# Row-by-row fetches, a new prologue and ramps in PSUM in a four-layer graph network kernel

## The diff under test

The prologue no longer has VectorE count the edges of 49 target windows and 25 source windows one window at a time. ScalarE counts the source windows with 24 Sign activations that sum over the row. The target windows' ends come from a sample of every 128th record, compared with all windows in one operation. The tables of overlapping records, RECX and RECY, are gone; records are gathered from rows of 128. `x` is loaded later in SyncE's queue, and 10 of the 25 pad scatters are issued before the record gathers.

In both gathered sum passes and in the last pass, 28 tiles each, and in the mean pass 14, are not gathered by GpSimd. Two tiles of every 56 (in the mean pass one) are fetched by SyncE and ScalarE, each with 128 DMAs of one row of 512 bytes, whose address comes from a register loaded from a table of offsets; each of the two engines has two buffers for this. The offsets are worked out in the prologue and stored in PLD.

In the global softmax and in the attention, the ramp that VectorE compares with the keys is a float32 copy in PSUM in place of IOTA or IOTAB in SBUF. Small products of the softmax that were in that bank share another one, single-buffered.

```diff
+FETCH_EVERY = 56
...
+        IOTAP, IOTAG = PS[7][:, 0:WN], PS[3][:, 0:WD]
...
+        FE = FETCH_EVERY
+        SP_TILES, ACT_TILES, SP_TYPED, ACT_LATE = range(FE - 3, NT0, FE), range(FE - 1, NT0, FE), range(FE - 3, NTL, FE), range(FE - 1, NTL, FE)
+        FETCH = {SUM0 + 1: (SP_TILES, ACT_TILES), SUM0 + 2: (SP_TILES, ACT_TILES), MEAN: (range(0), ACT_LATE), TYPED: (SP_TYPED, ACT_LATE)}
...
+        def fetch(e, k, tiles, table):
+
+            regs, flat = [], table.rearrange("n d -> (n d)").bitcast(U8)
+            for i, t in enumerate(tiles):
+                s, _, place = fetched(k, t)
+                row, col = divmod(place_row(k, t), NTB)
+                if i >= 2:
+                    e.wait_ge(s_mm, fours_before[k] + tiles[i - 2] // 4 + 1)
+                for r in range(128):
+                    if r % 16 == 0:
+                        for g in regs:
+                            e.free_register(g)
+                        regs[:] = [e.alloc_register(f"f{k}_{t}_{r + j}") for j in range(16)]
+                        e.load(regs, WTAB[1 + row:2 + row, col * 128 + r:col * 128 + r + 16], bass_reorder=False)
+                    b = e.snap(regs[r % 16], donate=True, min_val=0, max_val=512 * (table.shape[0] - 1))
+                    e.dma_start(place[r:r + 1, :].bitcast(U8), flat[bass.ds(b, 512)].rearrange("(a b) -> a b", a=1)).then_inc(s, 16)
...
-            wk, wi = rs(0), slotb(3)
-            msk = [slotb(1, F32), slotb(2, F32)]
+            wi = slotb(3)
             v.memset(work2, 1.0).then_inc(prep.sem, prep.one())
-            v.wait_ge(s_types, 16)
-            v.tensor_scalar(wi, slot(3), 0.0, None, ALU.not_equal).then_inc(prep.sem, prep.one())
+            for b in range(1, NW):
+                v.memset(EDGE[:, b - 1:b], 0.5 - b).then_inc(prep.sem, prep.one())
+            v.wait_ge(s_src, 16)
+            v.tensor_scalar(wi, slot(0), 8, None, ALU.arith_shift_right).then_inc(prep.sem, prep.one())
+            own_done(prep)
+            v.tensor_copy(SRCW, wi).then_inc(prep.sem, prep.one("src_windows"))
...
-            tot1, st1, cum1, steps = (ST[:, 64 * k:64 * k + ND] for k in range(4))
-            v.tensor_scalar(wi, slot(1), 7, None, ALU.arith_shift_right).then_inc(prep.sem, prep.one())
-            own_done(prep)
-            v.tensor_copy(wk, wi).then_inc(prep.sem, prep.one())
-            v.memset(cnt1, 0.0).then_inc(prep.sem, prep.one())
-            for b in range(ND):
-                v.wait_ge(prep.sem, prep.n)
-                v.tensor_scalar(msk[0], wk, float(b), None, ALU.is_equal, ALU.add,
-                                accum_out=cnt1[0:EP, b:b + 1]).then_inc(prep.sem, prep.one())
-            prep.at["cnt1"] = prep.n
...
-            for b in range(NW):
-                v.wait_ge(prep.sem, prep.n)
-                v.tensor_scalar(rs(1 + b % 2), wk, float(b), None, ALU.is_equal, ALU.add,
-                                accum_out=bn[0:EP, b:b + 1]).then_inc(prep.sem, prep.one())
-            prep.at["windows"] = prep.n
-            v.wait_ge(s_prep_t, 3)
-            v.tensor_copy(bt, PS[1][:, 0:NW]).then_inc(prep.sem, prep.one())
+            v.memset(over[:, 0:1], float(E)).then_inc(prep.sem, prep.one())
+            v.memset(over[:, NW:NW + 1], 0.0).then_inc(prep.sem, prep.one())
+            v.wait_ge(s_prep_t, 2)
+            v.tensor_scalar(over[:, 1:NW], PS[1][:, 0:NW - 1], 0.5, 0.5 * E, ALU.mult, ALU.add).then_inc(prep.sem, prep.one())
+            own_done(prep)
+            v.tensor_tensor(bt, over[:, 0:NW], over[:, 1:NW + 1], ALU.subtract).then_inc(prep.sem, prep.one())
...
+            sampi, sampf = SMP, ST[0:112, 408:415]
+            v.wait_ge(s_smp, 16)
+            v.tensor_scalar(sampi, sampi, 21, None, ALU.arith_shift_right).then_inc(prep.sem, prep.one())
+            own_done(prep)
+            v.tensor_copy(sampf, sampi).then_inc(prep.sem, prep.one())
+            own_done(prep)
+            hit = ringf[0:112, 0:ND * NTB].rearrange("p (b c) -> p b c", c=NTB)
+            v.tensor_tensor(hit, IOTA[0:112, 0:ND].unsqueeze(2).to_broadcast([112, ND, NTB]),
+                            sampf.unsqueeze(1).to_broadcast([112, ND, NTB]), ALU.is_ge).then_inc(prep.sem, prep.one())
+            own_done(prep)
+            v.tensor_reduce(below[0:112, :], hit, AX_X, ALU.add).then_inc(prep.sem, prep.one("below"))
+            v.wait_ge(s_prep_t, 3)
+            v.tensor_tensor(cum1[:, 0:ND - 1], PS[2][:, 0:ND - 1], IOTA[:, 1:ND], ALU.add).then_inc(prep.sem, prep.one())
...
+            v.tensor_copy(IOTAP, IOTA[:, :]).then_inc(misc.sem, misc.one("iota"))
...
-                v.scalar_tensor_tensor(out=junk[:, t % 2, :], in0=IOTA[:, :], scalar=KEY0[:, t:t + 1],
+                v.scalar_tensor_tensor(out=junk[:, t % 2, :], in0=IOTAP, scalar=KEY0[:, t:t + 1],
...
-                    v.tensor_tensor((OHB, OHT)[a // 4 % 2][:, 0:b - a, :], IOTAB[:, :].unsqueeze(1).to_broadcast([128, b - a, WN]),
+                    v.tensor_tensor((OHB, OHT)[a // 4 % 2][:, 0:b - a, :], IOTAP.unsqueeze(1).to_broadcast([128, b - a, WN]),
...
+            v.tensor_copy(IOTAG, IOTA[:, 0:WD]).then_inc(pre1.sem, pre1.one())
...
-                    v.tensor_tensor(OBR[:, t % 52:t % 52 + 4, :], IOTAB[:, 0:WD].unsqueeze(1).to_broadcast([128, 4, WD]),
+                    v.tensor_tensor(OBR[:, t % 52:t % 52 + 4, :], IOTAG.unsqueeze(1).to_broadcast([128, 4, WD]),
...
+                    if t in fetched_in(i):
+                        s_fetched, count, rows = fetched(i, t)
+                        t_.wait_ge(s_fetched, count)
...
+            a_.wait_ge(prep.sem, prep.at["src_windows"])
+            for b in range(1, NW):
+                if b > 2:
+                    a_.wait_ge(s_over, b - 2)
+                a_.activation(JUNKW[b % 2], SRCW, ACT.Sign, bias=EDGE[0:EP, b - 1:b], accum_out=OVER[0:EP, b - 1:b]).then_inc(s_over, 1)
...
+                if layer < 2:
+                    a_.wait_ge(s_pld, 80)
+                    a_.wait_ge(s_tab, TAB_PUT[f"h{layer + 1}"])
+                    fetch(a_, SUM0 + layer + 1, ACT_TILES, TAB[layer + 1])
...
+            def pads(w0, w1):
+                for w in range(w0, w1):
+                    p.indirect_dma_start(ROWD, bass.IndirectOffsetOnAxis(ap=PADP[:, w:w + 1], axis=0), PADROW, None).then_inc(
+                        s_padput, 16)
+
+            p.wait_ge(prep.sem, prep.at["padp"])
+            p.wait_ge(s_fill, 16)
+            pads(0, PADS_FIRST)
             p.wait_ge(prep.sem, prep.at["tb"])
             for b in range(NTB):
-                p.indirect_dma_start(RRI[:, b, :], None, RECX,
+                p.indirect_dma_start(RRI[:, b, :], None, REC1R,
                                      bass.IndirectOffsetOnAxis(ap=SI[:, 44 + b:45 + b], axis=0)).then_inc(s_rr, 16)
-            p.wait_ge(s_recy, 16)
             for b in range(NTB):
-                p.indirect_dma_start(RTI[:, b, :], None, RECY,
+                p.indirect_dma_start(RTI[:, b, :], None, REC2R,
                                      bass.IndirectOffsetOnAxis(ap=SI[:, 44 + b:45 + b], axis=0)).then_inc(s_rt, 16)
-            p.wait_ge(prep.sem, prep.at["padp"])
-            p.wait_ge(s_fill, 16)
-            for w in range(NW):
-                p.indirect_dma_start(ROWD, bass.IndirectOffsetOnAxis(ap=PADP[:, w:w + 1], axis=0), PADROW, None).then_inc(s_padput, 16)
+            pads(PADS_FIRST, NW)
...
                         p.wait_ge(s_mm, base4 + (t - SLOTS) // 4 + 1)
-                    p.indirect_dma_start(GD[:, t % SLOTS, :], None, table,
-                                         bass.IndirectOffsetOnAxis(ap=idx[:, t:t + 1], axis=0)).then_inc(s_ring[t // 4 % 12], 16)
+                    if t not in fetched_in(i):
+                        p.indirect_dma_start(GD[:, t % SLOTS, :], None, table, bass.IndirectOffsetOnAxis(ap=idx[:, t:t + 1], axis=0)
+                                             ).then_inc(s_ring[t // 4 % 12], 16)
...
-            s_.dma_start(RECX, bass.AP(REC1.tensor, 0, [[16, E // 16 + 1], [1, 128]])).then_inc(s_recx, 16)
-            s_.dma_start(RECY, bass.AP(REC2.tensor, 0, [[16, E // 16 + 1], [1, 128]])).then_inc(s_recy, 16)
+            s_.dma_start(SMP, REC1.rearrange("(p c l) o -> p c (l o)", c=NTB, l=128)[:, :, 127],
+                          allow_slow_non_contiguous=True).then_inc(s_smp, 16)
...
+                s_.wait_ge(s_tab, TAB_PUT[f"h{layer + 1}"])
+                fetch(s_, SUM0 + layer + 1, SP_TILES, TAB[layer + 1])
```

More of the change, by code:

```diff
@@ L9 @@
 BF16 = mybir.dt.bfloat16
+U8 = mybir.dt.uint8
 I32 = mybir.dt.int32
@@ L29 @@
 LAST = E - 128
+ROWS_E = 784
+PADS_FIRST = 10
 DUMP = NT0 * 128
@@ L164, in program @@
         s_ring = [sem(f"rows_land{i}") for i in range(12)]
-        s_quad = [sem(f"ordered_land{i}") for i in range(8)]
+        s_quad = [sem(f"rows_in{i}") for i in range(8)]
         s_oh, s_mm, s_ad = sem("onehots"), sem("summed"), sem("added")
@@ L220, in program @@
         BUFS = [RECA, RECB]
```

(133 more changed lines are left out.)

90 lines of the change are left out of this document (36 added, 54 removed).

## What the kernel has to compute

```python
h = relu(layernorm(x)); x = x + L0(h)   # three times tanh((segment_sum(relw[type200] * h[dst], src) + h) @ W),
                                        # then a softmax over all edges and one weighted segment_sum to src
h = relu(layernorm(x)); x = x + L1(h)   # 8 heads of attention: softmax over the edges of each dst, h[src] weighted
h = relu(layernorm(x)); x = x + L2(h)   # mean over the edges of each dst of nei_W h[src] + edge_W edge_attr
h = relu(layernorm(x)); x = x + L3(h)   # segment_sum to dst of h[src] through one of two matrices, by edge_type_2
```

## Baseline

| | |
|---|---|
| median of three runs | 8414.17 us (8405.2 to 8419.44) |
| the profiled execution | 8404.53 us, span 8402.8 us |
| GpSimd (POOL) | 6133.9 us busy, 73% |
| VectorE (DVE) | 5524.2 us busy, 66% |
| TensorE (PE) | 4863.3 us busy, 58%, mean granted clock 0.682 |
| ScalarE (ACT) | 1307.1 us busy, 16% |
| the chain that ended last | POOL 48%, issue 19%, PE 16%, DVE 10%, DMA 5% |

### Its profile

How to read it: one execution, slowest core, us unless ns; L and a number is a source line. 1 busy time by engine, 2 the same in 40 slices (tenths; PEclk the granted TensorE clock), 3 DMA queues, 4 the chain that set the end, 5 groups by cost and what they waited for, 6 DMA issues and landing times.

```text
span 8402.8 us, 83291 instructions
## 1 busy us (share of the span) xinstructions
PE 4863.3 (58%) x18373; PEld 3672.0 (44%) x18373; DVE 5524.2 (66%) x18601; ACT 1307.1 (16%) x3858; POOL 6133.9 (73%) x6205
## 2 busy tenths in 40 slices
PE   1444449955556556565666657777756666644444
PEld 1333337734334344343333335555545555633333
DVE  7755548866665666658888877777775555644444
ACT  1222227700000000013333321111120000100000
POOL 3777779877776777767777747777747777477776
PEclk9666659977777777776766765555557777855555
DMA  4222225511112111121111122222223333322212
GB/s 107 83 77 77 79 70 144 134 53 53 53 53 61 53 53 53 53 61 48 49 48 48 48 59 77 77 74 76 74 70 106 106 106 106 94 53 53 53 53 63
DMA packets 497194, 599.44 MB, mean 71 GB/s; under 512 B 116565, under 2 KB 387717, under 8 KB 496680
## 3 DMA queue, kind: packets, MB, share of 16 engines
q0 software_dynamic: 184928, 385.91, 17.8%
q1 hardware_dynamic: 308748, 206.79, 8.8%
q10 hardware_dynamic: 3020, 1.36, 0.1%
HBM read 505.75 MB, written 94.66 MB: 71 GB/s over the span
## 4 chain that ended last, share of the span: by engine, by line
POOL 48%; issue 19%; PE 16%; DVE 10%; DMA 5%; ACT 1%; DVEq 1%; POOLq 0%; SPq 0%; ACTq 0%
POOL RING L2075 22%; PE PS L1535 10%; POOL RING L2088 9%; POOL ROWD L2058 8%; POOL RING L2097 5%; PE PS L1532 3%; DMA RING<-TAB,IDX 3%; POOL RC L2097 3%; DVE RB L884 1%; DVE HN L882 1%; DMA ROWD<-RB,IDX 1%; DVE RC L518 1%; PE PS L1606 0%; DVE OH L870 0%; PE PS L1557 0%
## 5 line engine op out<-in xcount | busy, mean ns | idle before, releaser
L1535 PE MATMUL PS<-RB,RING 128*128 128x256 f32 x4836 | 1535.5, 479 | 912.0 <-DMA RING<-TAB,IDX 831.1
L2075 POOL DMA_INDIRECT RING<-TAB,IDX x1612 | 1532.8, 951 | 549.7 <-issue 460.1
L1535 PEld LDWEIGHTS PS<-RB,RING 128*128 128x128 f32 x4836 | 1105.7, 239 | 1341.5 <-issue 703.3
L884 DVE TENSOR_TENSOR RA<-RA,PS 128x256 f32 x1612 | 665.0, 413 | 680.5 <-PE PS L1535 658.8
L2088 POOL DMA_INDIRECT RING<-TABQ,IDX x806 | 896.7, 1113 | 276.5 <-issue 242.5
L2075 POOL DMA_INDIRECT RING<-TABN,IDX x830 | 785.1, 946 | 350.6 <-issue 239.9
L2058 POOL DMA_INDIRECT ROWD<-RB,IDX x830 | 835.5, 1007 | 265.4 <-issue 243.1
L2075 POOL DMA_INDIRECT RING<-TABM,IDX x830 | 785.0, 946 | 332.1 <-issue 252.6
L884 DVE TENSOR_TENSOR RB<-RB,PS 128x128 f32 x1660 | 465.3, 280 | 552.7 <-PE PS L1535 549.4
L1535 PE MATMUL PS<-OH,RING 128*128 128x128 f32 x2216 | 563.3, 391 | 407.5 <-DMA RING<-TABM,IDX 405.7
L867 DVE TENSOR_SCALAR RB<-IOTA,KEY,WE 128x256 f32<-128x256 f32 x1612 | 729.3, 453 | 103.6 <-ACT RA L1859 45.6
(11 more groups left out here) (429 smaller groups left out, 9403.2 us busy)
## 6 DMA issues: line engine op xcount, KB each, us to landing
RC<-in_edge_attr_dram SPq DMA_DIRECT2D x830, 64.0 KB
RING<-ROWD SPq DMA_DIRECT2D x201, 264.0 KB, 2.9
RB<-KRD SPq DMA_DIRECT2D x52, 512.0 KB
RA<-KRD SPq DMA_DIRECT2D x52, 512.0 KB
RING<-TAB,IDX POOLq DMA_INDIRECT x1612
ROWD<-RB,IDX POOLq DMA_INDIRECT x830, 2.3
RING<-TABN,IDX POOLq DMA_INDIRECT x830
RING<-TABM,IDX POOLq DMA_INDIRECT x830
```

The lines of the kernel that those rows point to most:

```text
L884: v.tensor_tensor(sl, sl, sums_of(k, weighted), ALU.add).then_inc(s_ad, 1)
L1535: m = t_.matmul(sums_of(t, wide), rows, ramp, start=True, stop=True)
L2075: p.indirect_dma_start(GD[:, t % SLOTS, :], None, table, bass.IndirectOffsetOnAxis(ap=idx[:, t:t + 1], axis=0)).then_inc(s_ring[t // 4 % 1 ...
```

## A guess before measuring

GpSimd's indirect DMAs were taken to set the pace of the passes; 8414 - 50 (prologue) - 105 (fetches) - 75 - 40 (ramps) = 8144, say 8140 us, range 8060 to 8265.

## Timing with the edit

New time over old: 0.9566, so faster.

The changed kernel takes 8047.01 us, median of four runs (8043.28 to 8051.53), the kernel before 8411.74 us (8405.2 to 8419.44): the ratio is 0.9566, with a 95% interval from 0.955 to 0.9583. That is 365 us less. The profiled executions have spans of 8402.8 and 8049.8 us, 353.0 us apart, and it is these 353 us that the traces can share out.

A forecast was written before the change was run, and what follows sets the result against it.

The forecast's parts named there:

- the right three places: Where the change was to act on GpSimd's pace: prologue 50 us, fetches 105 us, ramps 75 and 40 us gained.
- Ramps: Softmax and attention passes: ramp in PSUM brings back 129 and 100 us at most, counted as 75 and 40.
- The mechanism of the ramps: Softmax and attention passes: VectorE comparing two SBUF operands may slow GpSimd's gathers, 1113 and 1068 ns against 951.
- Fetches: Gathered sum, mean and last passes: 98 tiles taken off GpSimd at 1.24 us, 121 us at most, 105 counted.
- The condition: Passes with fetched tiles: one row issue must stay under 0.54 us for the fetching queues to keep up.
- the slower outcome: Four passes with fetched tiles: shared queue hardware makes a row cost 0.65 us, about 8800 us total; slower 0.08.
- Prologue: Before the first scatter: 50 us gained of 76 us of VectorE's window counting, moving all that follows earlier.

## Looking back

### Why the prediction was right or wrong

The prediction was 8140 us with a range from 8060 to 8265; the measured 8047.01 us lies below it, as the gain was 365 us and not about 270. The prediction named the right bound, GpSimd's indirect DMAs, and the right three places, but sized the largest of them at little over half: 115 us for the ramps, which brought 198.

**What made the kernel faster:** GpSimd paces the passes, and the change takes time off GpSimd in three ways. The largest is that VectorE no longer holds it up in the softmax and the attention. With the three ramps that VectorE compares with the keys put back from PSUM into SBUF, and nothing else, the kernel took 8237.76 us, 203 us more than the 8034 us that the measured ratio gives for the changed kernel on that chip; the two passes lasted 125 and 74 us longer. With all tiles gathered by GpSimd again it took 8161.38 us, 127 us more than 8034. With the new prologue as the only change, the kernel took 8333.61 us, 63 us less than the kernel before on the same chip.

**Ramps, the step that failed.** The prediction bounded the gain in the softmax pass (gathers from TABQ) and the attention pass (from TABG) at 129 and 100 us from the gathers' means, 1113 and 1068 ns against 951, and then cut it to 75 and 40, because "Rows are also wider there, and VectorE is over 80% busy in the softmax". The passes gained 120 and 78 us. Neither reason held. The wider rows cost nothing: gathers of the 528-byte rows of TABQ fell to 947 ns, what the 512-byte rows of TABN take, and the 544-byte rows of TABG have the same median. And VectorE kept up, going from 82% to 90% busy in the softmax pass, as its work did not change (920 us instead of 935). The attention's bound was the looser one: its gathers fell by 93 ns, to 975, not by 120; VectorE has further operations there on two operands in SBUF (the weighting of the gathered rows, L1260 of the kernel before, 682 ns each), which the change leaves alone. 28 ns a gather are 23.3 us in the pass; gathers that end 0.81 to 0.83 us after such a weighting ends, 100 of them, are 19.5 us of it. No run took these operations away.

**The mechanism of the ramps was right.** The claim was that comparisons with both operands in SBUF slow GpSimd. With the one-hot ramps in SBUF as float32 instead of bf16, and the score product's ramp left in PSUM, the gathers from TABG were as slow as before (1061 ns against 1068), so it is the place and not the type; those from TABQ took 1068 ns. With only the score product's ramp in SBUF the gathers from TABQ rose from 947 to 987 ns, so a product of two SBUF operands counts too, if less. How it comes about stands in the same two traces: of the gathers from TABQ, 366 of the 370 that took over 50 ns more than the median ended 0.81 to 0.83 us after a VectorE instruction of that kind, so a gather that meets one waits until it is over. This also says why the score product costs less though VectorE is longer at it: it lasts 479 ns and holds a gather up for 165 ns on average, the comparison lasts 1219 ns and holds one up for 596. The Trainium skill has this as a rule in "SBUF — State Buffer", section "Who interferes with whom": a VectorE instruction with two SBUF inputs contends with a GpSimd instruction that reads SBUF. The traces agree: these indirect DMAs take their indices from SBUF (the tile IDX), and a gather from TABQ takes 1118 ns with all three ramps in SBUF against 947 with them in PSUM. The same section infers that `tensor_tensor` does not stall the generation of descriptors; for these indirect DMAs the measurement decides otherwise, at 121 ns a gather with the one-hot comparison alone in SBUF.

**Fetches, right and a little under-sized.** The 98 tiles that SyncE and ScalarE fetch row by row, at 1.24 us of GpSimd each, were 121 us at most, of which 105 were counted, "with some loss where TensorE waits". The passes with fetches became 121 us shorter: no loss. (With all tiles on GpSimd again the same passes were 118 us longer.) The condition was right, a row under 0.54 us; a row took 0.42 us in both queues at once, so the slower outcome of 0.65 us a row and 8800 us did not come.

**Prologue, under-sized by 12 us, with a cost overlooked.** The prediction took 50 us as gained of the 76 that it put on VectorE's counting of windows; the first scatter came 62 us earlier, and as the only change the prologue brought 63. What the prediction missed is that the fetches' offsets take a way through HBM: SyncE stores them at 1604.20 us, loads them at 1620.07 and only then stores the table that GpSimd waits for. The gap between GpSimd's last one-hot matrix and the first gather grew from 30.2 to 45.4 us. With this pair of DMAs behind the table's stores it was 33.2.

Counted together: -62 for the prologue, -121 for the fetches, -198 for the ramps and +28 between them (15 of these right ahead of the first gather, of which the offsets explain 12) are the 353 us between the two profiled executions; forecast were 50, 105, 115 and nothing.

### What to carry to other kernels

When a stream of GpSimd's DMAs sets the pace, compare the mean and the median of one DMA by stage: a mean above the median, in the stages where VectorE works on two operands in SBUF, is time to be had by copying the operand that never changes to PSUM, with VectorE's own instruction no slower (1217 ns either way here). Look at the long instructions first: each hold-up lasted as long as the rest of the VectorE instruction did. In the softmax pass 120 us of at most 129 came back, though VectorE had been 82% busy. When a queue that stores a table is given another job, look at whether the job waits on its own DMA ahead of the table.

### What was not expected of the hardware

- SyncE and ScalarE, each issuing one-row DMAs of 512 bytes with an address from a register, take 0.40 and 0.42 us a row side by side (36.44 us for 90 on SyncE, 53.33 us for 128 on ScalarE); the DMA instruction itself takes 228 and 235 ns at the median; the rest is a register move (29 ns), the loads of 16 registers at a time (1233 and 1303 ns at the median, about 80 ns a row) and short gaps.
- 1792 such DMAs in each queue in each gathered sum pass did not slow GpSimd's gathers: 951 ns from TAB with them, and 951 with all tiles gathered by GpSimd.
- The score product and the one-hot comparison both read two operands in SBUF. The first, 385 us busy in the pass, adds 40 ns to a gather; the second, 245 us busy, adds 121 ns, as its instructions are longer and a gather that meets one waits for its end: it is over 0.81 to 0.83 us after that, where an undisturbed gather takes 0.94 us in all.
